# Two 16-head attentions: key and query rows of a contraction laid out strip by strip, filled by DMAs and GpSimd

## The edit

A group's four heads occupy 32 neighbouring rows of hi and lo. Before, a head's four strips of 8 rows stood together (maximum, and three products), so a matmul with a permutation matrix (pick) had to put each group's rows in place. After, the contraction is three strips of 32 rows, each holding the same 32 rows of hi or lo for the whole group (keys: hi, lo, hi; queries: hi, hi, lo), and the maxima take rows 96 to 99. Group 0 is still placed by matmuls with a pick matrix that is a quarter as large: its first half of keys is spread into planes by ScalarE, its second half by VectorE in both attentions, and its queries are copied by ScalarE. For groups 1 to 3, SyncE starts three DMAs for keys into kc (now 1024 wide, with row 96 and up cleared once) and three for queries straight into qp; GpSimd then makes each plane of kpad as kc times a row mask plus a row of ones. The step "top" no longer repeats the queries' two matmuls: it transposes the maxima alone, and ScalarE writes rows 96 to 127 of qp alone. VectorE clears parts of kc and qp in the load phase, GpSimd clears qp's rows again during the second projection, and the clearing of kpad by GpSimd at the start of attention 0 is gone.

```diff
@@ -164,10 +164,11 @@
         self.sums = sb("sums_sb", [P, HG])
         self.pack = sb("pack_sb", [P, 32])
         self.rows = sb("rows_sb", [P, HG])
-        self.onerow = sb("onerow_sb", [P, HG + 1])
+        self.onerow = sb("onerow_sb", [P, HG])
         self.hi = [sb(f"{x}hi", [P, S], F32R) for x in "kq"]
         self.lo = [sb(f"{x}lo", [P, S], F32R) for x in "kq"]
-        self.pick = sb("pick", [P, 4, G, P], F32R)
+        self.pick = sb("pick", [P, 4, P], F32R)
+        self.kc = [sb(f"kc{i}", [P, S], F32R) for i in range(2)]
         self.kpad = sb("kpad", [P, G, HG, S], F32R)
         self.v = sb("v", [P, CH, G, P])
         self.mz = sb("mz", [P, 2, CB, P], F32R)
@@ -225,6 +226,9 @@
         dve.memset(K.maskq[:], 0.0).then_inc(self.s_clear, 1)
         dve.memset(hb.mz[:].bitcast(F32), 0.0)
         dve.memset(hb.rr[:].bitcast(F32), 0.0)
+        for i in range(2):
+            dve.memset(hb.kc[i][MROW:, :].bitcast(F32), 0.0)
+        dve.memset(hb.qp[MROW:, :, :].bitcast(F32), 0.0)
 
         for n in range(NB):
             dve.wait_ge(self.s_t, n + 1)
@@ -267,6 +271,10 @@
         if load:
             block.sync(load.sync)
             block.gpsimd(load.gpsimd)
+        else:
+            @block.gpsimd
+            def _(pool):
+                pool.memset(hb.qp[MROW:, :, 0:nq].bitcast(F32), 0.0)
 
         @block.tensor
         def _(pe):
@@ -387,8 +395,8 @@
             if (job.g, x) not in made:
                 made.add((job.g, x))
                 timed.append((n - 2 + KEYS_AT + 0.1 * x, ("keys", job.g, x)))
-        timed.append((n - 2 + KEYS_AT + 0.25, ("queries", n, 0)))
-
+        if not job.g:
+            timed.append((n - 2 + KEYS_AT + 0.25, ("queries", 0, job.q0 // BANK)))
 
         if n <= last - late:
             timed += [(n + 2 + RECIPROCAL_AT, ("reciprocal", n, 0)), (n + INVERSE_AT, ("inverse", n, 0))]
@@ -399,17 +407,17 @@
 
 MAX_FROM, MAX_TO, TOP_AT, KEYS_AT, RECIPROCAL_AT, INVERSE_AT = -0.3, 0.7, 0.8, 0.0, 0.1, 2.6
 LAG = 2
-WORK_STEPS = ("max", "top", "keys", "queries", "inverse", "sums", "spread", "pack")
+WORK_STEPS = ("max", "top", "inverse", "sums", "spread", "pack")
 WORK, TILES = 4, 3
 RING, OUTPUTS = 3, 4
 
 
-def attention_phase(nc, K, hb, tag, jobs, scale, late, ahead=(), clear=False):
+def attention_phase(nc, K, hb, tag, jobs, scale, late, ahead=(), first=False):
 
     ph = Phase(nc, tag)
     kpad, qp, v, rr = hb.kpad, hb.qp, hb.v, hb.rr
     widest = max(job.qw for job in jobs)
-    kc = [ph.sb(f"kc{i}", [P, BANK], F32R) for i in range(2)]
+    kc = hb.kc
     pr = [ph.sb(f"pr{i}", [P, HG, widest]) for i in range(RING)]
     mx = ph.sb("mx", [P, 2, CB, 2, HG])
     oe = [ph.sb(f"oe{i}", [P, widest]) for i in range(OUTPUTS)]
@@ -432,17 +440,18 @@
     s_ahead = ph.sem("ahead")
 
     steps, last = attention_steps(jobs, late), len(jobs) - 1
-    work = {s: banks.place(n) for n, s in enumerate(s for s in steps if s[0] in WORK_STEPS)}
+    nq = max(job.q0 + job.qw for job in jobs)
+    picked = [s for s in steps if s[0] in ("keys", "queries") and not s[1]]
+    work = {s: banks.place(n) for n, s in enumerate(s for s in steps if s[0] in WORK_STEPS or s in picked)}
     tile_no = {s[1:]: n for n, s in enumerate(s for s in steps if s[0] == "score")}
     chunk_no = {s[1:]: n for n, s in enumerate(s for s in steps if s[0] == "weigh")}
     keys_no = {s[1:]: n for n, s in enumerate(s for s in steps if s[0] == "keys")}
     s_kd = [ph.sem(f"keys_padded{i}") for i in range(len(keys_no))]
-
-    DIRECT = len(jobs[0].halves)
+    s_kc, s_qd = ([ph.sem(f"{x}_strips{g}") for g in range(1, G)] for x in ("key", "query"))
 
     selected = {(s[1], jobs[s[1]].tiles[s[2]][0]): at for at, s in enumerate(
         s for s in steps if s[0] == "score" and jobs[s[1]].ends_diagonal(s[2]))}
-    s_sel, s_clear = ph.sem("masked"), ph.sem("planes_cleared")
+    s_sel = ph.sem("masked")
 
     chunk_tiles = {}
     for (n, i), at in tile_no.items():
@@ -452,16 +461,18 @@
 
         @block.sync
         def _(sp):
+            for g in range(1, G):
+                heads = slice(32 * g, 32 * g + 32)
+                if g > 2:
+                    for x in range(NB):
+                        sp.wait_ge(s_kd[keys_no[g - 2, x]], HG)
+                for strip, part in enumerate((hb.hi, hb.lo, hb.hi)):
+                    sp.dma_start(kc[g % 2][32 * strip:32 * strip + 32, :].bitcast(F32),
+                                 part[0][heads, :].bitcast(F32)).then_inc(s_kc[g - 1], 16)
+                for strip, part in enumerate((hb.hi, hb.hi, hb.lo)):
+                    sp.dma_start(qp[32 * strip:32 * strip + 32, g, 0:nq].bitcast(F32),
+                                 part[1][heads, 0:nq].bitcast(F32)).then_inc(s_qd[g - 1], 16)
             for kind, n, i in steps:
-                if kind == "keys" and keys_no[n, i] >= DIRECT:
-
-                    at, a = keys_no[n, i], slice(BANK * i, BANK * i + BANK)
-                    banks.read(sp, work[kind, n, i])
-                    if clear:
-                        sp.wait_ge(s_clear, at - DIRECT + 1)
-                    for j in range(HG):
-                        r = slice(32 * j, 32 * j + 32)
-                        sp.dma_start(kpad[r, n, j, a].bitcast(F32), kc[at % 2][r, :].bitcast(F32)).then_inc(s_kd[at], 16)
                 if kind == "out" and n <= last - late:
 
                     qw = jobs[n].qw
@@ -494,12 +505,15 @@
         @block.gpsimd
         def _(pool):
             zero = pool.to_reg(0.0)
-            if clear:
-
-                for g, x in [k for k in keys_no if keys_no[k] >= DIRECT]:
-                    pool.memset(kpad[:, g, :, BANK * x:BANK * x + BANK].bitcast(F32), 0.0).then_inc(s_clear, 1)
             for s in steps:
                 kind, n, i = s
+                if kind == "keys" and n:
+
+                    a = slice(BANK * i, BANK * i + BANK)
+                    pool.wait_ge(s_kc[n - 1], 16 * 3)
+                    for j in range(HG):
+                        pool.tensor_scalar(kpad[:, n, j, a], kc[n % 2][:, a].bitcast(F32), hb.rows[:, j:j + 1],
+                                           hb.onerow[:, j:j + 1], ALU.mult, ALU.add).then_inc(s_kd[keys_no[n, i]], 1)
                 if kind == "score" and jobs[n].ends_diagonal(i):
 
                     c = jobs[n].tiles[i][0]
@@ -520,25 +534,19 @@
             K.load_table(act, ACT.Exp)
             for s in steps:
                 kind, n, i = s
-                if kind == "keys":
-                    at = keys_no[n, i]
-                    if at == 0:
-                        w = banks.filled(act, work[s])
-                        for j in range(HG):
-                            act.activation(kpad[:, n, j, BANK * i:BANK * i + BANK], w, ACT.Identity,
-                                           bias=hb.onerow[:, j:j + 1], scale=hb.rows[:, j:j + 1]).then_inc(s_kd[at], 1)
-                        act.wait_ge(s_kd[at], HG)
-                        act.sem_inc(banks.free[work[s][0]], 1)
-                    elif at >= DIRECT:
-                        w = banks.filled(act, work[s])
-                        if at >= DIRECT + 2:
-                            act.wait_ge(s_kd[at - 2], 16 * HG)
-                        act.activation(kc[at % 2][:], w, ACT.Identity,
-                                       bias=hb.onerow[:, HG:]).then_inc(banks.free[work[s][0]], 1)
-                if kind in ("queries", "top"):
-
+                if kind == "keys" and not n and not i:
+                    w, at = banks.filled(act, work[s]), keys_no[n, i]
+                    for j in range(HG):
+                        act.activation(kpad[:, n, j, 0:BANK], w, ACT.Identity,
+                                       bias=hb.onerow[:, j:j + 1], scale=hb.rows[:, j:j + 1]).then_inc(s_kd[at], 1)
+                    act.wait_ge(s_kd[at], HG)
+                    act.sem_inc(banks.free[work[s][0]], 1)
+                if kind == "queries":
+                    act.activation(qp[0:MROW, 0, BANK * i:min(nq, BANK * i + BANK)], banks.filled(act, work[s])[0:MROW, 0:min(nq, BANK)],
+                                   ACT.Copy).then_inc(banks.free[work[s][0]], 1)
+                if kind == "top":
                     job, w = jobs[n], banks.filled(act, work[s])
-                    act.activation(qp[:, job.g, job.q0:job.q0 + job.qw], w[:, 0:job.qw], ACT.Copy)\
+                    act.activation(qp[MROW:, job.g, job.q0:job.q0 + job.qw], w[MROW:, 0:job.qw], ACT.Copy)\
                        .then_inc(banks.free[work[s][0]], 1)
                 if kind == "score":
                     job = jobs[n]
@@ -572,7 +580,7 @@
         def _(dve):
             for s in steps:
                 kind, n, i = s
-                if kind == "keys" and 0 < keys_no[n, i] < DIRECT:
+                if kind == "keys" and not n and i:
                     w, at = banks.filled(dve, work[s]), keys_no[n, i]
                     for j in range(HG):
```

(68 more changed lines are left out.)

## The computation

```python
q, k, v = (split_heads(x @ W) for W in (Wq, Wk, Wv))        # (2, 16, 1024, 8)
scores = einsum('bhqd,bhkd->bhqk', q, k)                     # causal mask, / sqrt(8)
x = layernorm(x + softmax(scores) @ v @ Wo + bo)
...
Q, K, V = hs @ q_w + q_b, hs @ k_w + k_b, hs @ v_w + v_b
scores = einsum('bhsk,bhtk->bhst', Q[..., :4], K) / sqrt(4)  # 16 heads, no mask
attn = softmax(scores) @ V                                   # then o_w, router, 8 experts, top 2
x = layernorm(x + hs + 0.3 * moe_out)
... # a 16-head attention with 64 features, then 14 experts, top 2
```

## Baseline

| | us |
|---|---|
| time, median of 3 runs (lowest to highest) | 472.56 (472.21 to 473.26) |
| profiled execution, its own time | 470.89 |
| span of its slowest core (all cores 464.7 to 469.2) | 469.2 |
| TensorE busy (matmuls) | 410.8 (88%) |
| TensorE weight loads, beside the matmuls | 252.5 (54%) |
| VectorE busy | 282.2 (60%) |
| ScalarE busy | 244.3 (52%) |
| GpSimd busy | 92.2 (20%) |

### One profiled run, no edit

The page is one execution under the profiler, slowest core; times in us unless marked ns, Lnnn a source line. Parts: engine busy times, 40 slices in busy tenths (PEclk is TensorE's granted clock), DMA queues, the critical chain, the costliest instruction groups (busy, mean ns, idle before and its releaser), DMA issues. The chain is left out here.

```text
span 469.2 us, 7516 instructions; the slowest of 8 cores (464.7 to 469.2 us)
## 1 busy us (share of the span) xinstructions
PE 410.8 (88%) x2555; PEld 252.5 (54%) x2555; DVE 282.2 (60%) x736; ACT 244.3 (52%) x473; POOL 92.2 (20%) x136
## 2 busy tenths in 40 slices
PE   4879999999999998677899996978899889997992
PEld 2446556555545554344666563855564455544892
DVE  2379986869536611538777701645678978572533
ACT  1336475757677662533566773547384342324453
POOL 5181001121212421200000001304001475310000
PEclk9999999999999999998899999889799998999797
DMA  5101030100000000001116100972525000000000
GB/s 138 48 23 46 18 72 11 38 7 3 8 3 7 8 7 1 0 1 40 44 26 168 51 5 0 281 221 46 134 46 134 1 2 0 2 0 2 0 1 11
DMA packets 25721, 19.45 MB, mean 41 GB/s; under 512 B 11380, under 2 KB 22452, under 8 KB 25300
## 3 DMA queue, kind: packets, MB, share of 16 engines
q1 hardware_dynamic: 25252, 17.81, 14.9%
q0 software_dynamic: 432, 1.18, 0.8%
HBM read 11.75 MB, written 1.18 MB: 28 GB/s over the span
## 5 line engine op out<-in xcount | busy, mean ns | idle before, releaser
L551 ACT ACTIVATE attn_pr<-psum 128x512 f32<-128x512 f32 (+1 forms) x216 | 112.6, 587 | 50.0 <-PE psum L682 49.8
L610 DVE TENSOR_REDUCE attn_mx<-psum 128x1 f32<-128x512 f32 x128 | 82.7, 685 | 18.2 <-PE psum L670 17.7
L670 PE MATMUL psum<-kpad,qp 128*128 128x512 f32 (+3 forms) x256 | 87.6, 397 | 6.4 <-ACT qp L541 2.2
L682 PE MATMUL psum<-qp,kpad 128*128 128x256 f32 (+3 forms) x320 | 79.8, 336 | 1.8 <-ACT attn_pr L551 1.3
L606 DVE CUSTOM_DVE_ANT_0 psum<-psum,maskq_sb 128x128 f32<-128x128 f32 (+3 forms) x128 | 59.2, 520 | 28.1 <-PE psum L670 27.9
L670 PEld LDWEIGHTS psum<-kpad,qp 128*128 128x128 f32 x256 | 44.4, 192 | 47.0 <-issue 30.2
L682 PEld LDWEIGHTS psum<-qp,kpad 128*128 128x128 f32 x320 | 52.8, 190 | 23.9 <-ACT attn_pr L551 14.1
L695 PE MATMUL psum<-attn_pr,v 128*32 128x256 f32 (+3 forms) x640 | 61.3, 455 | 0.4 <-POOL attn_pr L508 0.2
L130 PE MATMUL psum<-maskq_sb 128*128 128x512 bf16 (+1 forms) x124 | 32.7, 417 | 6.0 <-PEq L67 3.9
L508 POOL TENSOR_SCALAR_AFFINE_SELECT attn_pr<-attn_pr 128x512 f32<-128x512 f32 x32 | 20.3, 634 | 81.4 <-ACT attn_pr L551 81.4
L1289 ACT ACTIVATE attn_p<-psum 128x512 f32<-128x512 f32 (+3 forms) x40 | 17.8, 468 | 31.0 <-PE psum L1405 30.9
(11 more groups left out here) (186 smaller groups left out, 635.6 us busy)
## 6 DMA issues: line engine op xcount, KB each, us to landing
ex_w<-in_w SPq DMA_DIRECT2D x44, 128.0 KB, 3.1
kpad<-attn_kc SPq DMA_DIRECT2D x52, 64.0 KB, 2.0
pick<-in_pick POOLq DMA_DIRECT2D x1, 1024.0 KB
attn_qa<-attn_qa SPq DMA_DIRECT2D x2, 512.0 KB, 4.2
attn_kb<-attn_ka SPq DMA_DIRECT2D x2, 512.0 KB, 4.6
attn_values<-attn_vs SPq DMA_DIRECT2D x2, 512.0 KB, 3.8
ex_w<-attn_values SPq DMA_DIRECT2D x2, 512.0 KB
ex_w<-in_x SPq DMA_DIRECT2D x2, 256.0 KB, 3.9
```

Source lines behind the costliest of these rows:

```text
L551: act.activation(pr[chunk_no[n, c] % RING][:, j:j + heads, a:a + w], tiles[at % TILES][:, 0:heads * w].rearrange("p (j q) -> p j q", q=w), ...
L610: last_read = dve.reduce_max(dst, w[:, 0:heads * keys].rearrange("p (j k) -> p j k", j=heads), AX.X, negate=True)
L670: last = pe.matmul(w[:, keys * h:keys * h + keys], qp[:, job.g, q:q + P], kpad[:, job.g, j + h, BANK * x:BANK * x + keys], start=True, sto ...
L682: last = pe.matmul(tiles[at % TILES][:, job.at(c, h)], kpad[:, job.g, j + h, P * c:P * c + P], qp[:, job.g, job.q0 + a:job.q0 + job.qw], s ...
```

## Timing with the edit

Run time stayed within half a per cent, up by 0.49%.

The changed kernel took 475.06 us (median of 20 runs) against 472.22 us (20 runs) for the kernel before: 1.0049 times as long, 95% interval 1.0030 to 1.0067. It is slower by half a per cent. Its profiled execution took 473.25 us, and the span of its slowest core is 471.5 us.

A forecast was written before the change was run, and what follows sets the result against it. VectorE was taken to limit attention 0 first and TensorE later, with attention 1 near TensorE's limit. -7.7 +3 in attention 0, -4 in attention 1, -0.5 at the start, +1.2 for waits: -8 us, 464.5 us, range 458.5 to 470.5.

The forecast's parts named there:

- the sum: Whole kernel: -7.7 +3 in attention 0, -4 in attention 1, -0.5 at the start, +1.2 for waits: -8 us.
- the price of GpSimd's planes: Both attentions, 24 planes each: at 1.1 us a plane, eight take 9 us; job 0's maxima cover most of that.
- TensorE's waits on planes: Term for waits on GpSimd's planes: +1.2 us.
- My way to the slower side: Planes take 2.2 us each, first diagonal masks queue (+8 us), attention 1 waits some 7 us: about 476 us; slower 0.09.
- TensorE's 100%: Attention 0, 60 to 120 us: TensorE busy 59.7 of 60 us at full clock, taken as the limit.
- attention 0's jobs 2 to 7: Removed matmuls at 0.24 us wide, 0.13 narrow: 9.6 us in attention 0, some 7.7 in these TensorE-saturated jobs.
- 4 us forecast for the whole phase: Attention 1, near TensorE's limit: 4.7 us of matmuls removed, entered in the sum as -4.
- Group 0's keys on VectorE: Attention 0, VectorE-limited stage: second half of the keys adds four ops of about 0.75 us, +3 us.
- The load phase: Start of kernel: projections wait for a weight DMA until 10.95 us; smaller pick may land it up to 1 earlier; -0.5.
- VectorE's new clearings: Load phase: new memsets at 0.9 ns a column, 5.5 us, end near 8.3 us, before the projections start at 10.95.

## Afterwards

### Why the prediction was wrong: a train of GpSimd planes shut VectorE out of a 0.17 us minimum

**The main cause.** I forecast 464.5 us, 8 us faster; the kernel took 475.06 us, slower by 0.49%. What stood between them is one instruction of the second attention. VectorE's 128x8 minimum, which joins the negated maxima over the two halves of the keys and has two SBUF operands, took 0.17 us before the change and 5.35 to 6.20 us after it on all eight cores, because GpSimd made 24 planes back to back beside it, from SBUF to SBUF. TensorE idled 6.8 us behind it, in front of the first scores. With one wait that lets the planes of groups 2 and 3 start only after the minimum, all work otherwise the same, the minimum took 0.17 us again and the kernel 464.52 us. With the planes left in place and the minimum written as a reduction of one SBUF operand, it took 0.17 us and the kernel 466.21 us. With planes that each wait for the end of the one before, the minimum took 0.17 to 0.64 us and the kernel 468.99 us. That the first of these times equals the forecast is chance: without the stall the middle of the eight cores ended 5.2 us earlier than before the change, not 8 us, since other terms of the sum were off too. The Trainium skill, page "SBUF — State Buffer", section "Who interferes with whom", says that a VectorE instruction with two SBUF inputs contends with a GpSimd instruction that reads SBUF, that a reduction never does on this chip, and that the loser is blocked for the whole instruction. The trace agrees on the first two; the hold it shows is longer, up to eight planes of 0.75 us when they follow each other without a gap.

**The step that failed: the price of GpSimd's planes.** The sum put what the planes do to VectorE at nothing, without a reason. I looked at them only as something that TensorE might wait for: how long eight take, when group 1 is ready. That part was even too careful: a plane took 0.77 us, not 1.1, and group 1 came in time in both attentions. The sum allowed 1.2 us for TensorE's waits on planes. No such wait shows in either attention; in their place stand 4.9 us between the second attention's first matmul and its first score (18.2 us before, 23.1 after, medians of the cores). By stages, for a typical core: attention 0 was to gain 4.7 us and gained 2.2, the second attention was to gain 2.8 us and lost 2.6, the load phase was to gain 0.5 us and lost 1.3. I never asked what VectorE does with SBUF while the planes run. My way to the slower side had the wrong mechanism too: planes of 2.2 us that come late.

**TensorE's 100% were not a full engine.** I read 59.7 busy of 60 us as saturation and took 7.7 us off attention 0's jobs 2 to 7, for matmuls that start 0.24 us apart but count 0.40 us each. From its first score to its last output attention 0 got 5.8 us shorter (146.6 to 140.8 us), and a job with the queries 512 to 1023 got 1.1 us shorter on average, not the 1.9 us of its eight removed matmuls. After the change TensorE still read 29.5 and 29.9 busy of 30 us, with VectorE at 26.2 and 24.5. Matmuls that start 0.24 us apart and count 0.40 us each overlap, so the row still reads full when each starts up to 0.16 us late. That VectorE sets the pace in those gaps is my reading; no run tests it. The Trainium skill, page "Perfetto Trace Analysis", section "Identifying the Most-Contended Engine", says that matmul busy time is no good measure of how near TensorE is to its limit, since matmuls are pipelined, and names MFU (the share of peak floating-point work) and the busy share of weight loads instead; by the trace the weight loads were busy 17.3 of 30 us before, 58%. The direction of this step was right, and its size three quarters right. In the second attention the flow from first score to last output gained 2.3 us (56.5 to 54.2), of 4 us forecast for the whole phase.

**Group 0's keys on VectorE.** I charged 3 us in the stage that VectorE limits. The four operations took 2.96 us, as charged, and attention 0's first score came 3.6 us later. The rest goes with TensorE's clock, a term that the sum lacked: on six cores TensorE ran at 1.2 GHz for 10.2 us near 31 us and the first score came 20.0 us after the first matmul; on the two cores where it did so for 3.4 us it came after 18.1 us. The same two values, with the same stretches of clock, stand in three more kernels that keep these four operations. Before the change it came after 15.1 or 16.4 us, with no such stretch. When ScalarE made these planes instead, the first score came 2.0 us earlier by the median. TensorE still waited 0.9 us for their bank, which ScalarE held for 2.78 us.

**The load phase.** I forecast 0.5 us less and got 1.3 us more (18.7 to 20.0 us, median of the cores). The sum rested on the slowest core, where a weight DMA let the projections start only at 10.95 us; on five of the eight they started by 8.89 us. It also had VectorE's new clearings end near 8.3 us and nothing behind them. They ended at 9.33 us, VectorE's copy of the transposed input stood behind them, and the projections then waited for that copy until 10.18 us on every core. With the clearing on GpSimd, attention 0 started 2.0 us earlier, but the kernel took 472.92 us, a gain over the changed kernel that the intervals do not separate from none.

**Rivals.** TensorE ran at its lower clock (1.2 GHz) for 20.5 us in the second attention on all cores, against 6.8 us before (two stretches of 3.4 us on seven cores, one of 6.8 us on the eighth). That is no rival as the main cause: the stretch begins near 210 us, ahead of the stall, and with the stall gone it still lasts 13.7 us, while the kernel is then 1.6% faster than before the change. Those 13.7 us lie mostly under maxima that VectorE paces at 0.6 us each, and the first score comes 1.0 us sooner after the phase's first matmul than before the change (17.2 against 18.2 us), so the slower TensorE costs little there.

**What stays open.** Without the stall the first score of the second attention came 5.7 to 5.9 us earlier (17.2 to 17.4 us after the phase's first matmul instead of 23.1), but the kernel's ratio to the kernel before fell from 1.0049 to 0.9842 with the wait, to 0.9870 with the one-operand minimum and to 0.9916 with the spaced planes, which is 9.8, 8.5 and 6.3 us of 472.22. Most of this spread lies in the slowest core alone. The middle of the eight cores (the median of their spans, averaged over the executions that the ratios use) ended at 469.1 us in the changed kernel (466.7 us before the change), and at 461.5, 461.8 and 461.4 us with the three cures: 7.2 to 7.7 us earlier, whichever the cure. The slowest core ended on average 3.8 us behind the middle one in the changed kernel, and 1.9, 2.7 and 5.3 us behind it with the cures. Why, with 17, 4, 4 and 9 executions, these runs don't settle, nor where the last 1.3 to 2.0 us of the middle core lie. The small edits behave alike: the middle core ended at 467.2 us with ScalarE's keys alone and at 466.8 with GpSimd's clearing alone, and at 458.9 us with both and the wait, 2.6 us earlier than with the wait alone. Yet the kernel then took 464.99 us, no less than the 464.52 with the wait alone, as its slowest core ended 4.2 us behind the middle one (three executions).

### What to carry to other kernels

Before work is moved to an idle GpSimd, list what VectorE does with two SBUF operands in that stretch, however small: a 0.17 us instruction on the chain can cost 6 us. Three cures are cheap: start the train after the instruction, write the instruction as a reduction of one SBUF operand (a cast with one operand was held too, for 0.53 us), or let each GpSimd operation wait for the one before. And price removed matmuls by what paces the stage, not by TensorE's busy share; read the start of a phase from all cores, not from the slowest alone.

### What the runs showed of the hardware

- VectorE was shut out not for one GpSimd instruction but for a train of them: 5.35 to 6.20 us, seven to eight planes that start 0.75 us apart. With 0.12 us added between their starts (0.87 us apart) the longest wait was 0.64 us in all.
- In attention 0 of the changed kernel, two small VectorE operations that met a train of eight planes took 0.53 us (a cast of 16 columns, one SBUF operand) and 0.71 us (two operands), where 0.17 to 0.18 us is usual. So some operations with one SBUF operand are held as well, while a reciprocal beside the same train took its usual 0.24 us, and a reduction across a running train its usual 0.17 us:

```profile
79.36 6.04 POOL L515 TENSOR_SCALAR kpad<-kc,rows_sb,onerow_sb 128x512 fp32r<-128x512 f32 x8
...
82.37 0.24 DVE L629 RECIPROCAL attn_rd<-attn_dn 128x16 f32<-128x16 f32 x1
...
82.64 0.53 DVE L633 CAST attn_rh<-attn_rd 128x16 fp32r<-128x16 f32 x1
83.21 0.71 DVE L635 TENSOR_TENSOR attn_rh<-attn_rd,attn_rh 128x16 fp32r<-128x16 f32 x1
```

- Why this train let VectorE in after 0.71 us and the other only after seven or eight planes, no run here shows.
